# Constants inside the first layer's block, first loads on two queues, unused products in two waits, padding issued by ScalarE

## What was changed

The constants phase and its barrier are gone; the same memsets and selects open the streams of VectorE and GpSimd in layer 0's block. SyncE issues the weights of the attention, each with a semaphore of its own or of its kind, and ScalarE issues the small loads and the gates; ScalarE, VectorE and TensorE wait for what they use. The memset of the rest of `wcs[1]` moves to VectorE's start, tanh behind ScalarE's weight halves. TensorE runs unused products (128 x 512, of the constant ones) in three places: 11 before the first turn, 14 before the wait for batch 0's key squares, 10 at the head of layer 1's attention. Layer 1's padding goes from SyncE to ScalarE, two regions after each of the tiles 8 to 11.

```diff
--- before.py
+++ after.py
@@ -116,8 +116,6 @@
                 g["w13l"] = sb("w13_low", [P, KC * (E + 1) * 2 * F0], F16, l0)
                 g["w2h"] = sb("w2_high", [P, 3 * (E + 1) * C], F16, l0)
                 g["w2l"] = sb("w2_low", [P, 3 * (E + 1) * C], F16, l0)
-                phase_constants(nc, a, g)
-                end_of_phase(nc, g)
                 phase_layer0(nc, a, g, l1)
                 end_of_phase(nc, g)
             right = on_right(nc, l1)
@@ -134,50 +132,34 @@
     return lambda name, shape, dt=F32: ctx.enter_context(nc.sbuf_tensor(name, shape, dt, side="right"))
 
 
-def phase_constants(nc, a, g):
...
+def fill_constants(v, g, filled):
+
+    v.memset(g["mhalf"][:], -0.5)
+    v.memset(g["epst"][:], EPS)
+    v.memset(g["ones"][:], 1.0)
+    v.memset(g["padding"][:], 0.0)
+    v.memset(g["headsel"][:], 0.0).then_inc(filled, 1)
+    v.wait_ge(filled, 1)
+    v.memset(g["headsel"][0:D, 0:1], 1.0)
+    v.memset(g["padding"][:, NUMBER:NUMBER + 1], float(NTOK))
+    v.memset(g["headsel"][D:P, 1:2], 1.0)
...
+def choose_constants(pool, g, chosen):
+
+    pool.memset(g["ident"][:], 0.0).then_inc(chosen, 1)
+    pool.memset(g["triu"][:], 1.0).then_inc(chosen, 1)
+    pool.wait_ge(chosen, 2)
+    pool.affine_select(out=g["ident"][:], in_=g["ident"][:], compare_op=ALU.not_equal, fill=1.0,
+                       base=0, pattern=[[-1, P]], channel_multiplier=1).then_inc(chosen, 1)
+
+    pool.affine_select(out=g["triu"][:], in_=g["triu"][:], compare_op=ALU.is_gt, fill=0.0,
+                       base=0, pattern=[[1, P]], channel_multiplier=-1).then_inc(chosen, 1)
 
 
 class Weights:
@@ -668,6 +650,7 @@
         halves = lambda n, shape: [sb(f"{n}_{x}", shape, F16) for x in ("high", "low")]
 
 
+        graw = sb("gates_raw", [P, 4])
         wg, bo, gate64 = sb("wg", [P, KC, E]), sb("bo", [P, C]), sb("gate_over_64", [P, 1])
         rs, on = sb("o_rsum", [P, T, H]), sb("o_norm", [P, T, C])
         wos, onTs = halves("wo", [P, KC, C]), halves("o_cols", [P, KC, S])
@@ -722,6 +705,7 @@
         slot_step, blank = sem("slot_step"), sem("blank")
         last = B - 1
 
+        filled, chosen, gates_done, wq_in, wkv_in, wo_in = (sem(x) for x in ("filled", "chosen", "gates_done", "wq_in", "wkv_in", "wo_in"))
         consts_in, consts_ready, const_step = sem("consts_in"), sem("consts_ready"), sem("const_step")
         landed = [sem(f"landed{p}") for p in range(2)]
         s1_stats, s1_rstd, s1_norm, s1_turned, s1_cols = (sem(f"s1_{x}") for x in ("stats", "rstd", "norm", "turned", "cols"))
@@ -737,14 +721,11 @@
         d0, d1, d2, p1 = sem("dve_step0"), sem("dve_step1"), sem("dve_step2"), sem("pool_step1")
         D0, D1, D2, P1 = 4, 4, 4, 7
 
-        loads = [(cols[:], a["cols0"]), (wq[:], a["wq0"].rearrange("(k p) f -> p k f", p=P)), (wo[:], a["wo0"].rearrange("(k p) f -> p k f", p=P)),
-                 (wl[:], a["wlkv0"].rearrange("(k p) f -> p k f", p=P)),
-                 (wc[:, 0, :], a["wkv0"][0:P]), (wc[0:NS1, 1, :], a["wkv0"][P:DC]),
-                 (wg[:], a["wg0"].rearrange("(k p) e -> p k e", p=P)),
-                 (bo[:], a["bo0"].rearrange("(o n) -> o n", o=1).to_broadcast([P, C])),
-                 (gains[:].rearrange("p k d -> p (k d)"), a["gains"].rearrange("(o n) -> o n", o=1).to_broadcast([P, 2 * D])),
-                 (masku[:], a["mask"])]
-        n_consts = 16 * len(loads)
+        rows_of = lambda x, n: x.rearrange("(o n) -> o n", o=1).to_broadcast([P, n])
+        small = [(cols[:], a["cols0"]), (gains[:].rearrange("p k d -> p (k d)"), rows_of(a["gains"], 2 * D)),
+                 (graw[:, 0:2], rows_of(a["g_xattn"], 2)), (graw[:, 2:4], rows_of(a["g_ffn"], 2)), (masku[:], a["mask"]),
+                 (bo[:], rows_of(a["bo0"], C)), (wg[:], a["wg0"].rearrange("(k p) e -> p k e", p=P))]
+        n_consts = 16 * len(small)
 
         with nc.Block() as block:
             @block.sync
@@ -765,8 +746,11 @@
                     if isinstance(n, int) and n == 2:
                         pad_dummies(sp, g, g["z0"], DUMMY0, dummies_padded)
                     if isinstance(n, int) and n == -3:
-                        for dst, src in loads:
-                            sp.dma_start(dst, src).then_inc(consts_in, 16)
+                        sp.dma_start(wq[:], a["wq0"].rearrange("(k p) f -> p k f", p=P)).then_inc(wq_in, 16)
+                        sp.dma_start(wc[:, 0, :], a["wkv0"][0:P]).then_inc(wkv_in, 16)
+                        sp.dma_start(wc[0:NS1, 1, :], a["wkv0"][P:DC]).then_inc(wkv_in, 16)
+                        sp.dma_start(wl[:], a["wlkv0"].rearrange("(k p) f -> p k f", p=P)).then_inc(wkv_in, 16)
+                        sp.dma_start(wo[:], a["wo0"].rearrange("(k p) f -> p k f", p=P)).then_inc(wo_in, 16)
                     if within(n + 3, weights.parts):
                         weights.load(sp, n + 3, 1 - q)
                     if within(n - 1, B):
@@ -796,6 +780,8 @@
 
             @block.gpsimd
             def _(pool):
+                choose_constants(pool, g, chosen)
+
                 def rstd(m):
                     ch = Chain(pool, p1, m * P1)
                     pool.wait_ge(s1_stats, m + 1)
@@ -848,8 +834,14 @@
 
             @block.scalar
             def _(act):
-                act.wait_ge(consts_in, n_consts)
-                for w, halved in split:
+                for dst, src in small:
+                    act.dma_start(dst, src).then_inc(consts_in, 16)
+                act.wait_ge(wq_in, 16)
+                for i, (w, halved) in enumerate(split):
+                    if i == 1:
+                        act.wait_ge(wkv_in, 48)
+                    if i == len(split) - 1:
+                        act.wait_ge(wo_in, 16)
                     act.activation(halved[0], w, ACT.Copy, scale=WSCALE).then_inc(w_high, 1)
 
                 act.activation(wcs[0][NS1:P, 1, :], wc[0:NS1, 1, :], ACT.Copy, scale=WSCALE).then_inc(w_high, 1)
@@ -957,6 +949,8 @@
                         front_q(n + 1, 1 - q)
                     if within(n + 2, B):
                         front_lat_cols(n + 2)
+                act.wait_ge(consts_in, n_consts)
+                act.activation(g["gate"][:], graw[:], ACT.Tanh).then_inc(gates_done, 1)
                 over_batches(act, -2, step, stop=B)
 
                 def tile_step(s, q, filling):
@@ -982,6 +976,9 @@
 
             @block.vector
             def _(v):
+                fill_constants(v, g, filled)
+                v.memset(wcs[1][NS1:P, 1, :], 0.0).then_inc(w_low, 1)
+
                 def split_weights():
                     for i, (w, halved) in enumerate(split):
                         v.wait_ge(w_high, i + 1)
@@ -989,6 +986,7 @@
 
                 def constants():
                     v.wait_ge(consts_in, n_consts)
+                    v.wait_ge(gates_done, 1)
                     ch = Chain(v, const_step)
                     ch.link(v.tensor_scalar(gate64[:], g["gate"][:, 0:1], 1.0 / WSCALE, None, ALU.mult))
                     ch.link(v.scalar_tensor_tensor(gqk[:], gqk[:], D ** -0.5, knraw[:], ALU.mult, ALU.mult))
@@ -996,8 +994,6 @@
                     ch.link(v.tensor_tensor(gneg[:], gains[:, 0, :], gains[:, 1, :], ALU.mult))
                     ch.link(v.tensor_reduce(gmax[:], gneg[:], AX.X, ALU.max, apply_absolute_value=True))
                     ch.link(v.tensor_scalar(bias[:], gmax[:], -(D ** 0.5), None, ALU.mult))
-                    v.wait_ge(w_high, len(split) + 1)
-                    v.memset(wcs[1][NS1:P, 1, :], 0.0).then_inc(w_low, 1)
                     ch.link(v.tensor_copy(maskf[:].rearrange("p b t -> p (b t)"), masku[:]))
                     ch.link(v.tensor_scalar(maskf[:], maskf[:], BIG, -BIG, ALU.mult, ALU.add))
                     ch.link(v.tensor_scalar(maskf[:], maskf[:], bias[:, 0:1], None, ALU.add))
@@ -1238,8 +1234,10 @@
 
             @block.tensor
             def _(pe):
-                pe.wait_ge(consts_in, n_consts)
+                pe.wait_ge(chosen, 4)
                 ident = g["ident"]
+                pe.wait_ge(s1_stats, 1)
+                keep_busy(pe, g, O[0], 11)
 
                 def turn_lat(m):
                     pe.wait_ge(s1_norm, m + 1)
@@ -1299,6 +1297,8 @@
                             if t + k == 2:
                                 ins.then_inc(v_done, 1)
                             if t == 0 and k == 0:
+                                if isinstance(m, int) and m == 0:
+                                    keep_busy(pe, g, O[0], 14)
                                 pe.wait_ge(s1_ksq, 2 * m + 2)
                                 pe.wait_ge(rt.prefix_read, count(m - 2))
                             jt = t * KC + k
@@ -1375,9 +1375,12 @@
                         score(n, q, 1)
                         products(n, q, 0)
                     if isinstance(n, int) and n == -1:
+                        pe.wait_ge(w_low, 2)
+                    if front:
+                        project_q(f)
+                    if isinstance(n, int) and n == -1:
```

(32 more changed lines are left out.)

## The computation

```python
x = x + jnp.tanh(g_xattn[0]) * _L0_xattn_ref(ctx_768, _layernorm(x, axis=-1), mask_BxS2_bk0, ...)  # 4 heads, rms-normed q and k, masked
x = x + jnp.tanh(g_ffn[0]) * _L0_ffn_ref(_layernorm(x, axis=-1), ...)    # 8 experts, top 2, and a shared one
x = x + jnp.tanh(g_xattn[1]) * _L1_xattn_ref(_layernorm(x, axis=-1), ctx_768, ctx_768, ...)  # one head, softmax(q k) v
x = x + jnp.tanh(g_ffn[1]) * _L1_ffn_ref(_layernorm(x, axis=-1), ...)    # 8 experts, top 1, exact GELU
```

## Baseline

| | |
|---|---|
| time, median of 3 runs | 1166.01 us (1164.07 to 1169.62) |
| the profiled execution | 1164.57 us, its span 1162.7 us |
| busy: TensorE, VectorE, ScalarE, GpSimd | 88%, 62%, 51%, 41% of the span |
| first load of the constants phase issued | 0.80 us |
| TensorE busy in 0:10, 10:20, 20:30, 30:40, 40:50 us | 0.00, 1.97, 3.12, 7.72, 8.80 us |
| TensorE busy in 60:75 and 75:90 us | 14.53 and 15.00 us |
| granted clock in 790:800, 800:810, 810:820 us (head of layer 1's attention) | 0.62, 0.55, 0.94 |
| region padding of layer 1: eight issues on SyncE's queue | from 1049.12 us, 8.47 us in all |

### Profiler output for the unedited kernel

The page is one execution under the profiler, slowest core; times in us unless marked ns, Lnnn a source line. Parts: engine busy times, 40 slices in busy tenths (PEclk is TensorE's granted clock), DMA queues, the critical chain, the costliest instruction groups (busy, mean ns, idle before and its releaser), DMA issues. The chain is left out here.

```text
span 1162.7 us, 29174 instructions
## 1 busy us (share of the span) xinstructions
PE 1025.7 (88%) x7991; PEld 806.6 (69%) x7992; DVE 724.4 (62%) x2316; ACT 598.0 (51%) x1358; POOL 480.8 (41%) x590
## 2 busy tenths in 40 slices
PE   1899999999999996999999999985887878778996
PEld 1688777777777774777777777764666666555774
DVE  4567787878877774634444444333688787656564
ACT  2566666666666663434544544431544444454553
POOL 2445666665666542300000000005577776245554
PEclk9799999999999998999999999996999999898999
DMA  4112222211122112444444443324563332237542
GB/s 142 34 38 79 90 75 81 68 60 63 60 84 76 55 49 69 128 127 127 127 126 126 128 126 99 86 61 139 186 199 122 105 114 85 77 99 195 122 119 56
DMA packets 153546, 116.34 MB, mean 100 GB/s; under 512 B 87696, under 2 KB 141250, under 8 KB 153219
## 3 DMA queue, kind: packets, MB, share of 16 engines
q1 hardware_dynamic: 113234, 59.03, 18.8%
q10 hardware_dynamic: 29664, 27.05, 7.7%
q0 software_dynamic: 10576, 29.41, 7.5%
HBM read 51.82 MB, written 45.92 MB: 84 GB/s over the span
## 5 line engine op out<-in xcount | busy, mean ns | idle before, releaser
L1341 PE MATMUL a_out<-a_v_ones,a_probs 128*128 128x65 f32 x1024 | 138.6, 279 | 0.0
L1341 PEld LDWEIGHTS a_out<-a_v_ones,a_probs 128*128 128x128 f32 x1024 | 124.9, 192 | 14.5 <-issue 14.5
L523 POOL DMA_INDIRECT z_rows<-r_z_halves,r_slot_idx x96 | 95.9, 999 | 77.7 <-DVEq L505 42.4
L1865 POOL IOTA a_first_numbers<- 128x2 int32 x1 | 0.1, 130 | 298.1 <-POOLq L72 298.1
L908 ACT ACTIVATE a_probs<-a_scores,a_latent_bias,a_k_scales 128x256 f32<-128x256 f32 x128 | 65.3, 561 | 94.3 <-PE a_scores L1327 72.0
L1646 PE MATMUL a_front<-w_high,e_z_cols 128*128 (+1 forms) x416 | 89.0, 316 | 7.2 <-DMA e_z_cols<-z_rows 6.9
L1646 PE MATMUL a_scores<-w_high,e_z_cols 128*128 (+1 forms) x408 | 86.5, 314 | 1.6 <-DMA e_z_cols<-z_rows 1.6
L1666 PE MATMUL a_out<-w_high,e_hidden_high 128*128 (+3 forms) x309 | 84.5, 274 | 2.6 <-DVE e_hidden_low L1743 1.8
L1666 PE MATMUL a_out<-w_high,e_hidden_low 128*128 (+3 forms) x309 | 84.2, 272 | 0.0
L1666 PE MATMUL a_out<-w_low,e_hidden_high 128*128 (+3 forms) x309 | 84.1, 272 | 0.0
L827 POOL TENSOR_TENSOR a_k_scales<-a_square_sums,minus_half 128x16 f32<-128x16 f32 x16 | 46.4, 2902 | 81.5 <-DVEq L1083 81.5
(11 more groups left out here) (399 smaller groups left out, 3140.6 us busy)
## 6 DMA issues: line engine op xcount, KB each, us to landing
y_rows<-e_y_rows ACTq DMA_DIRECT2D x103, 128.0 KB, 1.7
w_stage<-in_v ACTq DMA_DIRECT2D x64, 128.0 KB, 2.4
w_stage_first<-in_w SPq DMA_DIRECT2D x18, 352.0 KB, 2.9
a_ctx_in<-in_ctx SPq DMA_DIRECT2D x32, 192.0 KB, 3.0
e_token_rows<-z_rows ACTq DMA_DIRECT2D x39, 129.0 KB, 2.2
z_rows<-padding_rows SPq DMA_DIRECT2D x16, 257.0 KB, 4.5
residual<-in_x SPq DMA_DIRECT2D x16, 256.0 KB, 2.9
z_rows<-r_z_halves SPq DMA_DIRECT2D x16, 256.0 KB, 2.2
```

The source lines that it names most:

```text
L523: pool.indirect_dma_start(self.rows, bass.IndirectOffsetOnAxis(ap=self.idx[p][:, k, t:t + 1], axis=0), self.zrow[p][:, t, :], None).then_i ...
L1341: ins = pe.matmul(O[t][:, h * (D + 1):(h + 1) * (D + 1)], pm[x][:, jt, t * P:(t + 1) * P], va[p][:, jt, h, :], start=i + x == 0, stop=i + ...
```

## Measured

New time over old: 0.9908, so faster.

The kernel takes 1156.30 us (1154.01 to 1158.15, four executions), against 1166.45 us for the kernel before: a ratio of 0.9908, interval 0.9886 to 0.9930, so 10.2 us less. In a second comparison it took 1157.69 against 1168.86 us, ratio 0.9898 (0.9871 to 0.9924), 11.2 us less. The forecast was 1151, range 1145 to 1157: the direction was right and the time lies inside the range, by 0.7 us, but the forecast gain was a third to a half too large (15.0 us from 1166.0).

What follows compares the result with a forecast made beforehand. TensorE was taken as busy nearly without a break through most of layer 0, so early gains travel to the end. Terms 12.6 + 2.2 + 1 + 1.5 = 17.3 us, less about 2, gave 1151 us, range 1145 to 1157.

Steps and rivals of the forecast that it cites:

- the serial start: Start of layer 0: late first load 3.9 us, mask 2.0, column copy 2.7, constants before the projection 4.0; 12.6 us together.
- the head of layer 1: Layer 1's head, granted clock 0.55 for 10 us: ten products return perhaps 3 us, delay the turn by 1; counted 1.
- the padding: Eight issues held SyncE and TensorE waited 3.2 us for a tile's columns; moving them to ScalarE counted 1.5 us.
- all lies in series on TensorE's path, 12.6 us together: Start of layer 0: the four waits, 3.9, 2.0, 2.7 and 4.0 us, were all taken as gain on TensorE's path.
- another item: Layer 1: slack that GpSimd keeps; about 2 us taken off for it and for loads competing on two queues.
- The 4.0 us between low halves and projection: Layer 0: low halves end at 22.90, projection starts at 26.88 after VectorE's constants and a memset; 4.0 us to go.
- The clock in layer 0: After the key squares' wait, clock 0.50 from 40 to 50 us: 14 products return 3 us less 0.8, so 2.2.
- GpSimd sets the pace afterwards, so I count 1: After layer 1's head: GpSimd sets the pace, so of perhaps 3 us returned by ten products only 1 was counted.
- the loss that the forecast named: On ScalarE the padding issues stand beside four tiles and may delay GELU; the padding was therefore counted at 1.5 us.
- The rival, clock lost later: From 60 to 780 us, extra products cost 3% of granted clock, 22 us; kernel takes 1172 us; chance of slower 0.02.

## Review

### Why the prediction was right in direction and too large in size

The forecast was 15.0 us less (1151, range 1145 to 1157); 1156.3 us and 10.2 us less were measured, 1157.7 and 11.2 less in a second comparison. The first time lies in the range by 0.7 us, the second just outside it, from a start that was 2.4 us higher. That it lies inside has some luck in it: the serial start, the largest term, brought about a third of what was forecast, and the head of layer 1 brought twice its term. By stretches of the traces, the start up to batch 0's query columns (ScalarE's first copy of them, which the first scores need) gives 7.4 us (mean of two traces of the kernel before 40.3 us, of two of the kernel after 33.0), the head of layer 1's attention 2.6 (27.2 without the ten products in four traces, 24.6 with them in seven), the padding 1.3 (37.4 us in five traces with SyncE's padding, 36.1 in six with ScalarE's). Together 11.3 us, of which in the mean about 3 are given back in between, as told below, and 1 in the fastest trace.

**The main cause** of the 10 us is the earlier start of layer 0 together with the unused products; the start alone is not it. The merged start without any products takes 1166.1 us against 1167.9 for the kernel before it (ratio 0.9983, interval 0.9963 to 1.0002), 24 of the products in the kernel before give a ratio of 0.9990 (0.9962 to 1.0017), and merged start and 35 products together, the padding where it was, take 1159.8 us (0.9923, interval 0.9892 to 0.9953). So the products on top of the merged start are worth 6.3 us. Their ten at the head of layer 1 bring 2.3 of these by time and 2.6 by traces; the 14 before the key squares together with the 11 bring batch 0's query columns from 35.9 us (one trace) to 33.2 (mean of five). What the 11 bring by themselves is not shown. The intervals are too wide to say how much of the 8 us is more than the sum of the two halves.

**The serial start, forecast at 12.6 us.** The step "all lies in series on TensorE's path, 12.6 us together" was mis-sized. The whole change moved the first projection from 26.88 to 17.33 us in the first trace, 9.5 us, and to 18.5 to 18.9 us in the other traces with two queues, 8 us. The merged start alone brings batch 0's query columns only 4.5 us earlier (35.85 against 40.3), and 2.1 us at layer 1's first load. What took the rest up to the query columns:
- The first rows came 5.7 us after their load's issue where it had been 3.3, because ScalarE's queue now loads beside SyncE's. With all small loads behind the weights on one queue it was 3.6 us, and the low halves were ready 1.2 to 2.7 us sooner. The forecast had taken off about 2 us for this and another item together.
- ScalarE makes the weights' halves in order before it copies the turned columns, so the copy waits for the key and value weights: they were there at 10.5 us in one trace and at 12.5 to 12.9 in the others with two queues. The forecast took the halves as out of the way.
- The 4.0 us between low halves and projection were VectorE's constants, and VectorE still has to compute them. They now stand in front of the squares of the queries, which begin 2.0 us after the tokens' copy instead of 0.6, and GpSimd's two steps behind them took 2.13 and 2.86 us instead of 1.77 and 2.08. TensorE waits for the end of exactly these, so 2.5 us of the 4.0 came back in the next wait: 1.4 from the later squares and 1.1 from GpSimd. GpSimd was that slow in all eight traces with the merged start; why is not shown. No run moves the constants behind the squares, which would show how much they cost.

**The clock in layer 0, forecast at 2.2 us.** About right: the query columns come 2.7 us earlier with the 14 and the 11 products (33.2 us, the mean of five traces from 31.4 to 35.1) than with neither (35.9, one trace). Without the 14 alone they come at 36.1 us, one trace. What the 14 do is put off the fall of the clock. With them it fell 1.2 and 1.7 us after TensorE's first work behind the wait in two traces and 7.2 to 7.9 us after it in five; without them, between 0.5 us before and 2.7 after it in four. So they do not hold the clock each time. In the merged kernels they did not lengthen the wait: TensorE sat idle another 0.2 to 1.6 us behind them, until GpSimd was done. Added to the kernel before they did, by 1.3 us (the forecast had 0.8), and batch 0's query columns came at 40.1 us, not earlier than its mean of 40.3.

The forecast left out the 11 products because the low halves decide when the projection starts. They do, and the first projection runs at the pace of half clock (256 columns every 0.213 us, 1.2 GHz, the lower level) with the 11 or without: for 2.7 to 5.9 us with them in six traces, for 2.7 to 5.3 without in five. Without the 11 alone the query columns come at 34.6 us, inside the spread of the kernels with both, and the kernel took 1160.5 us in its one execution. So no run shows a gain or a loss from the 11.

The Trainium skill, "TensorE: Matmul & The Clock Gate", Part 1, says that the point at which the clock rises varies between executions of one kernel. The traces agree: with the same instructions up to there, the first projection's products went over to the full pace at 21.2, 22.8 and 24.7 us, 2.7 to 5.9 us after the projection began.

**The head of layer 1, forecast at 1 us.** Right in sign, wrong in the step "GpSimd sets the pace afterwards, so I count 1". The first maxima (VectorE's first row maxima of the attention scores) come 2.6 us earlier after the layer's first load, and from the first maxima to the last it is 187.1 us without the ten products (four traces) and 186.8 to 188.8 with them (seven, 188.1 in the mean). So about 1 of the 2.6 us is given back there and the rest stays. GpSimd's last scatter of the attention comes 2.1 us earlier (257.3 us after the layer's first load against 259.4, means of the same traces): GpSimd sets a pace from batch to batch, but its first step comes earlier and so do all that follow. The mechanism was not always the forecast's. In three of the seven traces the ten ran at half clock (4.4 us), the turn came 0.8 us later than in the mean without them, and the projection ran at full clock (1.97 us instead of 3.78). In four they ran at full clock (2.3 us) and delayed nothing, but the projection fell back to half clock (3.5 us or more); the maxima still came 24.8 to 25.0 us after the load, against 24.1 to 24.4 in the three. Without the ten the kernel takes 1160.0 us, 2.3 more than with them beside it, with overlapping intervals.

**The padding, forecast at 1.5 us.** Measured 1.3 by stretches, and not by the forecast's arithmetic. TensorE's wait behind SyncE's padding was 3.2 us in the trace the forecast used and 4.5 to 5.2 in four others, so there was more to gain. On ScalarE the issues hold back the next tile's token rows: the offset waits 3.0 us for their landing, the GELU stands behind it, and two of the tiles beside the padding follow the tile ahead of them 0.8 and 0.7 us later than in the kernel before. This is the loss that the forecast named. By timing alone the two places cannot be told apart (ratios 0.9923, and 0.9908 and 0.9898, with intervals that overlap).

**The rival, clock lost later.** It did not happen as forecast: 3% over 720 us would have been 22 us. But something of the kind does exist in small. From batch 0's query columns to layer 1's first load, the kernel before takes 745.5 and 745.8 us, and eight traces with the merged start take 746.0 to 753.2, 748.0 in the mean. In the longest, time was lost twice. The query columns of batch 1 came 28.4 us after those of batch 0 instead of 24.4 to 25.2, and TensorE was at half clock for 10.2 us from 420 us on, in a stretch where it was not in either trace of the kernel before. Why the merged kernels meet more of this is not settled. It is not the unused products as such, since the merged start without any of them took 748.0 us there and the kernel before with 24 of them 745.5; no run isolates it further.

### What to carry to other kernels

Work that is moved off one wait has to be looked for in the next one: here VectorE's constants left the projection's path and stood, at a cost of 1.4 us, in front of the squares that the same TensorE waits for. A wait that can't be shortened can be filled with unused products if the work behind it is TensorE's own; all 35 together were worth 6.3 us here, the ten at one head 2.3, and one group showed no effect at all, so each group wants its own trace. Products that outlast the wait cost what they outlast it by (1.3 us once). A pipeline bound by another engine can still pass on most of what its first step gains. And first loads on a second queue are not free: seven small loads beside the first rows cost those rows 2 us, though with the loads on one queue the whole kernel took 0.991 of the kernel before, as with two.

### What the runs showed of the hardware

- The first two loads, 448 KB issued from 0.8 us on, were used 3.6 us later with one queue active (one trace; 3.3 to 3.5 us in three of the kernel before, which also has one queue) and 5.3 to 5.7 us later with two (seven traces). The DMA engines' busy share from 2 to 3 and from 3 to 4 us was 0.85 and 1.06 with one queue, 0.40 to 0.56 and 0.62 to 0.74 with two: the second queue did not fill them, it left them emptier.
- The granted clock fell and rose at other points in executions of nearly the same program, by up to 7 us, and this moved stretches by 1 to 4 us. Executions of one kernel spread over 2 to 10 us. One trace is one draw: the first trace of the kernel before had the shortest padding stretch of five (34.4 us against 37.4 to 38.6).
- GpSimd's elementwise product of 128 x 512 took 1.04 us each in the kernel before (two in 2.08) and 1.43 in the merged one (two in 2.86). In the kernel before it was VectorE that was held up beside it: a low half that takes 0.69 us took 1.52. In the merged one VectorE's instructions beside it took their usual 0.69. What decides which engine is held up, no run shows.
- While TensorE ran its first projection, from 26.88 to 29.4 us in the kernel before and from 18.57 to 23.8 us in the merged start without products, the profile's granted clock is 1.00, and yet 256 columns took 0.213 us, the pace of the lower level. So the pace of the products, not that column, tells the clock at the start of a program.
